# Gelu results of the expert tiles kept in PSUM, and the up products waiting for the low parts

**Profile.** How to read it: one execution, slowest core, us unless ns; L and a number is a source line. 1 busy time by engine, 2 the same in 40 slices (tenths; PEclk the granted TensorE clock), 3 DMA queues, 4 the chain that set the end, 5 groups by cost and what they waited for, 6 DMA issues and landing times. The chain is left out here.

```text
span 1091.1 us, 27394 instructions
## 1 busy us (share of the span) xinstructions
PE 1005.2 (92%) x7294; PEld 781.2 (72%) x7294; DVE 895.9 (82%) x2757; ACT 967.1 (89%) x3517; POOL 788.1 (72%) x1197
## 2 busy tenths in 40 slices
PE   5899999999999999999999999999989999999700
PEld 2478888888888888888888888888865555579600
DVE  5778889988889999888888888888766997778837
ACT  6899999999999999999999999999779999999534
POOL 6665567787877778777777777777746677777744
PEclk9899999999999999999999999999999999999955
DMA  5320000001000000000000000000044233321158
GB/s 151 103 75 14 14 19 24 23 26 32 30 25 24 26 24 14 16 19 13 16 14 16 13 17 15 18 13 16 19 115 132 93 108 107 94 88 37 47 202 270
DMA packets 53849, 57.91 MB, mean 53 GB/s; under 512 B 8108, under 2 KB 42783, under 8 KB 53700
## 3 DMA queue, kind: packets, MB, share of 16 engines
q1 hardware_dynamic: 36612, 35.11, 10.9%
q0 software_dynamic: 8640, 16.87, 4.7%
q10 hardware_dynamic: 8448, 4.20, 1.3%
HBM read 33.08 MB, written 23.97 MB: 52 GB/s over the span
## 5 line engine op out<-in xcount | busy, mean ns | idle before, releaser
L753 ACT ACTIVATE squares<-unit 128x128 f32<-128x128 f32 x1024 | 273.3, 303 | 3.8 <-PE unit L1225 3.5
L565 POOL TENSOR_TENSOR roped<-roped,rope_b 128x512 f32<-128x512 f32 x132 | 175.1, 1328 | 92.1 <-DVE rope_b L1085 90.0
L753 ACT ACTIVATION_READ_ACCUMULATOR squares<-unit 128x1 f32 x1024 | 235.2, 236 | 0.0
L1567 POOL DMA_INDIRECT y_rows<-y_out,place_y x142 | 155.2, 1093 | 52.1 <-issue 40.5
L1085 DVE TENSOR_TENSOR rope_b<-unit,sin_sb 128x512 f32<-128x512 f32 x256 | 174.1, 680 | 14.6 <-ACT squares L753 12.3
L731 ACT ACTIVATE probs<-scores,rr 128x256 f32<-128x256 f32 x256 | 124.3, 486 | 43.1 <-issue 29.5
L1046 DVE SCALAR_TENSOR_TENSOR acc<-pv,den,acc 128x128 f32<-128x128 f32 x448 | 145.5, 339 | 0.3
L1312 PEld LDWEIGHTS unit<-ident_wr,roped 128*128 128x128 f32 x1024 | 117.9, 141 | 31.7 <-ACT k_t L770 13.1
L1312 PE MATMUL unit<-ident_wr,roped 128*128 128x128 f32 x1024 | 135.3, 275 | 1.3 <-POOL roped L565 1.2
L574 POOL TENSOR_TENSOR roped<-roped,rr 128x1024 f32<-128x1024 f32 x64 | 121.5, 1899 | 13.0 <-DVE roped L1120 12.2
L594 POOL DMA_INDIRECT x_rows<-rows,place x108 | 109.1, 1010 | 22.6 <-issue 20.4
(11 more groups left out here) (304 smaller groups left out, 3050.9 us busy)
## 6 DMA issues: line engine op xcount, KB each, us to landing
shared<-y_rows SPq DMA_DIRECT2D x16, 512.0 KB, 5.6
x_all<-in_L_attn_x SPq DMA_DIRECT2D x32, 128.0 KB, 2.2
h_late<-in_L_ffn_W SPq DMA_DIRECT2D x16, 256.0 KB, 3.4
out_x<-hidden ACTq DMA_DIRECT2D x16, 256.0 KB, 3.4
rope_b<-x_rows SPq DMA_DIRECT2D x13, 258.0 KB, 2.9
tile_x<-x_rows SPq DMA_DIRECT2D x12, 258.0 KB, 3.3
y_rows<-y_out,place_y POOLq DMA_INDIRECT x142, 2.5
ga_b<-mod_dram SPq DMA_DIRECT2D x32, 64.0 KB, 3.0
```

Of the source, the lines that this page charges most:

```text
L565: pool.tensor_tensor(out=roped[parity][:, u, heads], in0=roped[parity][:, u, heads], in1=rope_b[:, u % 2, heads], op=ALU.add)\
L753: nc.scalar.activation(squares[:, c * D:(c + 1) * D], UN[0][:, c * D:(c + 1) * D], ACT.Square, accum_out=ssq[parity][:, u * H + c:u * H + ...
L1567: pool.indirect_dma_start(out=y_rows, out_offset=bass.IndirectOffsetOnAxis(ap=place_y[i % (2 * SLOTS)][:, s:s + 1], axis=0), in_=y_out[at] ...
```

**Timings so far.**

| what | value |
|---|---|
| median of 3 runs | 1093.91 us (1092.95 to 1095.8) |
| the profiled execution's own time | 1092.93 us |
| its span in the profile | 1091.1 us |
| TensorE busy over the span | 1005.2 us (92%) |
| ScalarE busy over the span | 967.1 us (89%) |
| VectorE busy over the span | 895.9 us (82%) |
| window 890 to 920 us: TensorE, ScalarE, VectorE busy | 30.00, 28.49, 24.23 of 30 us |
| window 800 to 830 us: TensorE, ScalarE, VectorE busy | 24.71, 25.57, 21.22 of 30 us |
| granted TensorE clock in both windows | 1.00 |
| Gelu, 128x512 and 128x256, mean | 687 and 487 ns |
| `hid_hi` pass over 128x1024, mean | 1061 ns |
| `hid_lo`, 128x512, mean | 692 ns |

**Task.**

```python
# ffn: inputs h (tokens x 128), W1 (8 x 128 x 512), W2 (8 x 512 x 128)
scores = softmax(inputs @ Wr + br)
weights = softmax over the top 2 of scores
hid = gelu(inputs @ W1[e] + b1[e], approximate=False)
expert_out = hid @ W2[e] + b2[e]
out = sum over e of weights[e] * expert_out[e]
x = x + gb * out
```

**Change tried.** Gelu writes its f32 result over its own input, in the PSUM bank of the up product, and not into `hidden` in SBUF. The high parts and the low parts are made from the PSUM bank. The bank is free for the next tile's up product only when the low part is made, so the up product k waits for the low part k of the tile before (`hid_split`), and not for the Gelu. Gelu's own wait for the low parts of the tile two back is gone, since `hidden` is. The last stage's sums get a buffer of their own.

```diff
-        hidden = [sb(f"hidden{k}", [P, FC, BIG]) for k in range(2)]
+        totals = sb("totals", [P, 4, BIG])
...
-        sums = [hidden[0][:, k, :].rearrange("p (g m) -> p g m", m=M) for k in range(CS)]
+        sums = [totals[:, k, :].rearrange("p (g m) -> p g m", m=M) for k in range(CS)]
...
                     def gelu(k):
                         wait(act, "up_done", FC * n + k + 1)
-                        if k == 0:
-                            wait(act, "hid_split", FC * (n - 1))
                         for one, cols in mine:
-                            nc.scalar.activation(hidden[parity][:, k, cols],
-                                                 UP[k // 2][:, (k % 2) * 512 + cols.start:(k % 2) * 512 + cols.stop],
-                                                 ACT.Gelu, bias=b_t[:, bass.ds(one * FC + k, 1)], scale=1.0 / WS)\
+                            of = UP[k // 2][:, (k % 2) * 512 + cols.start:(k % 2) * 512 + cols.stop]
+                            nc.scalar.activation(of, of, ACT.Gelu, bias=b_t[:, bass.ds(one * FC + k, 1)], scale=1.0 / WS)\
                                 .then_inc(S["gelu_done"], 1)
...
-                        nc.scalar.activation(hid_hi[n % RING][:, pair, 0:width(n)], hidden[parity][:, pair, 0:width(n)],
+                        nc.scalar.activation(hid_hi[n % RING][:, pair, 0:width(n)],
+                                             UP[k][:, :].rearrange("p (m t) -> p m t", t=512)[:, :, 0:width(n)],
                                              ACT.Copy).then_inc(S["hid_hi_done"], 1)
...
-                            nc.vector.tensor_tensor(out=hid_lo[n % RING][:, m, 0:width(n)], in0=hidden[parity][:, m, 0:width(n)],
+                            of = UP[k][:, (m % 2) * 512:(m % 2) * 512 + width(n)]
+                            nc.vector.tensor_tensor(out=hid_lo[n % RING][:, m, 0:width(n)], in0=of,
                                                     in1=hid_hi[n % RING][:, m, 0:width(n)], op=ALU.subtract)\
                                 .then_inc(S["hid_split"], 1)
...
-                        wait(pe, "gelu_done", FC * parts_to(n - 1) + len(parts(n - 1)) * (k + 1) if n else 0)
+                        wait(pe, "hid_split", FC * (n - 1) + k + 1 if n else 0)
```

**Outcome.** New time over old: 1.0040, so close to no change.

The changed kernel takes 1098.98 us (median of 9 runs, 1097.13 to 1100.82), against 1094.66 us for the kernel before in the same runs (10 runs, 1092.87 to 1096.16). The ratio is 1.0040, 95% interval 1.0030 to 1.0051: slower by some 4.3 us. The profiled execution of the changed kernel took 1100.17 us with a span of 1098.3 us, a slow one of its kind, while the profiled one of before (1092.93 us) was among the fastest of its own. So the two traces lie 7.2 us apart, more than the medians do.

What follows compares the result with a forecast made beforehand. It took TensorE to bound the expert stage (busy 30.00 of 30.00 us). Added waits of 1.8 + 0.5 = 2.3 us, some 0.5 absorbed, gave 1093.9 + 1.8 = 1095.7 us, range 1092.3 to 1099.0.

Steps and rivals of the forecast that it cites:

- the stall of the second tile: Up products of tile 1 waiting for tile 0's low parts: the forecast named no such delay and gave it no time.
- the clock: TensorE's granted clock in the expert stage: the forecast had no term for a change in it.
- the steady tiles cost nothing: Ordinary tiles of the expert stage: low parts are ready before the next tile's up products need them, so no added wait.
- low part 3 of an ordinary tile: Low parts run 891.78 to 894.38 us, next up products start at 893.57; part 3 is ready 1.1 us before product 3.
- TensorE gains nothing on the kernel before from shorter ScalarE passes: Expert stage: ScalarE may gain some 40 ns per copy from PSUM, but already keeps up, so no gain reaches TensorE.
- a Gelu 60 ns slower: Slow case: Gelu writing PSUM costs 0.24 us per tile, takes ScalarE to TensorE's pace and ends near 1098 us.
- the stall of the third tile: Third tile, turns from 816.44 us: its up product waits for low parts ready at about 818.7, 1.8 us late.
- the other tiles with routing work on VectorE: Four tiles with routing work between Gelu and low parts have no slack: 0.1 to 0.2 us each, 0.5 in all.
- the tile that the estimate took as its example: First low part starts at 886.89 us, is done at about 887.55; the up product started at 887.52, so no slack.
- some 0.5 us absorbed by waits that exist already: Of the 2.3 us of added waits in the expert stage, some 0.5 us vanish into waits already there.

**Why the prediction was right in kind and wrong in size.**

The main cause: the new wait for VectorE's low parts stalls TensorE at two tiles while the pipeline fills, 2.31 us before tile 1's up products and 1.86 us before tile 2's, and in this stretch of waits the granted TensorE clock falls to 1.2 GHz. With only the first two tiles put back the old way the kernel took 1093.68 us (0.9994 times before); with the wait alone added to the kernel before it took 1100.16 us (1.0062). The changed kernel took 1098.98 us (1.0040, 4.3 us over). The prediction was 1095.7 us with a range to 1099.0: the direction was right and the range held the time by a hair, but of 4.3 us lost it had 1.8. It gave 0.65 to a change within 0.3% and 0.28 to a loss of more; the loss was 0.4%. Two terms that its sum put at nothing failed it: the stall of the second tile, and the clock.

The stall that was left out can be seen in the kernel before, where the up products of tile 1 begin ahead of the low parts of tile 0:

```profile
810.55 0.38 PE L2106 MATMUL up<-x_hi,w_hi 128*128 128x512 f16 x1
...
812.10 1.29 DVE L1975 TENSOR_TENSOR hid_lo<-hidden,hid_hi 128x512 f16<-128x512 f32 x2
```

- **Right: the steady tiles cost nothing.** The step was that low part 3 of an ordinary tile is ready 1.1 us before product 3 of the next. From the sixth tile to the last the two traces stay 7.0 to 7.1 us apart in 24 of 31 tiles (extremes 6.78 and 7.33).
- **Right: TensorE gains nothing on the kernel before from shorter ScalarE passes** in steady tiles. They did get shorter (1061 to 1028 ns, 687 to 666 ns), and a tile still takes 6.05 us. The Trainium skill, page "ScalarE: Activation LUTs", section "Step-by-step: what each stage is for", says that ScalarE writes PSUM with less delay than SBUF; the trace agrees, since Gelu read PSUM in both kernels and lost 21 ns when its output moved there. The fear of a Gelu 60 ns slower was unfounded. Whether the shorter passes help where the pipeline fills is open: with the wait alone the kernel was slower than with the whole change, by intervals that just touch.
- **Wrong: the stall of the second tile was left out.** The sum named the third tile as the worst and gave nothing to the second. Yet tile 1's up products began at 810.55 in the kernel before, while VectorE, busy with routing work until then, made tile 0's low parts only from 812.10 on. The stall was measured at 2.31 us. Only 1.21 us of it sank into TensorE's idle 2.90 us before it transposes the rows of tile 3, because that idle time hangs on the stalled work: TensorE's routing product follows the up products of tile 1 in its order, VectorE waits for it (2.83 us in the changed kernel, none before), and `x_lo` of tile 2 (VectorE's low part of that tile's input), which ends TensorE's idle time, comes behind it. With the clock held up by 25 filler matmuls in the idle time, whose results nobody reads, `x_lo` of tile 2 was still 1.24 us late.
- **Right in size: the stall of the third tile.** 1.8 us were forecast, 1.86 measured, and its reason was VectorE's order: with the normalisation of late rows put behind the low parts the stall vanished and the kernel took 1096.49 us (1.0024) in place of 1098.98.
- **Wrong: the clock was taken as constant.** This is the larger error in the profiled execution. Behind each stall of the changed kernel the windows of its trace show a granted clock of 0.50 and matmuls 0.43 us apart in place of 0.215. With the 25 fillers the clock stayed at 1.00 from 812 to 828 us and the kernel took 1096.32 us (1.0024) in place of 1098.98 (1.0040). So the stalls proper cost some 2.6 us (0.0024 of 1094 us) and the clock the remaining 1.7 us of the medians, and 4.3 of 7.0 us in the profiled execution of the changed kernel. The intervals (1.0013 to 1.0035, 1.0030 to 1.0051) overlap at the edge, so the 1.7 us is a rough figure; but the mean granted clock of whole executions moved with it (median 0.968 in 11 executions of the changed kernel, 0.971 in 7 with the fillers). The Trainium skill, page "TensorE: Matmul & The Clock Gate", section "Wait — 56ns, not 53.3ns?", gives 426.7 ns between 512-column matmuls at 1.2 GHz and 215.7 ns at 2.4 GHz; the trace agrees, with 0.43 and 0.215 us. What the clock does at one stall is not fixed: with the wait alone it was 0.54 from 806 to 809 us, ahead of both stalls, then 1.00 behind the first and 0.50 behind the second; and with VectorE's normalisation moved it fell at 819 us although the second stall was gone.
- **Too high: the other tiles with routing work on VectorE.** Four of them were given 0.1 to 0.2 us each, 0.5 us in all. One waited, for 0.38 us, before the up products at 851.10; the tile that the estimate took as its example did not wait at all. (One more wait, 0.29 us, came at the last tile.)
- **Right in size: some 0.5 us absorbed by waits that exist already.** TensorE in the kernel before had three waits between 840 and 890 us which the changed kernel has no more:

```profile
846.31 0.39 PE L2137 MATMUL down<-hid_hi,w_hi 128*128 128x512 f16 x1 [0.66 <-ACT y_cols L1644]
...
856.02 0.63 PE L2095 MATMUL xt<-ident_wr,tile_x 128*128 128x128 f32 x4 [0.46 <-DVE x_lo L1956]
...
887.05 0.63 PE L2095 MATMUL xt<-ident_wr,rope_b 128*128 128x128 f32 x4 [0.37 <-DVE x_lo L1956]
```

The up products of tile 5 began 7.66 us behind (836.40 and 844.06), those of tile 13 7.22 us (887.52 and 894.74): 0.44 us less, with the new wait of 0.38 us counted in. So at the full clock the sum comes to 1.2 us for the second tile, 1.9 for the third (its up products were 3.15 us late with the fillers) and 0.4 to 0.5 absorbed, 2.7 us in all at the end of that trace.

**What to carry to other kernels.**

When a buffer's release moves from one engine to a later one, check the fill of the pipeline apart from its steady tiles: there the next product is right behind, nothing stands between, and side work on the releasing engine comes first in its order. Idle time ahead of an instruction absorbs a delay only if what ends that idle time does not itself hang on the delayed work. And stalls of some 2 us on TensorE in a stretch with little work can cost more than their length, since the matmuls behind them may run at half the clock: here 2.7 us for the stalls and 4.3 for the clock in one execution. Two tiles treated apart, with buffers of their own in SBUF, took the loss away (0.9994). Putting the release ahead of side work on VectorE in one step took one of the two stalls away (1.0024); doing it in both steps was not run.

**What the runs showed of the hardware.**

- The granted clock fell at different places in different profiled executions of nearly the same instruction stream: at 813 and 821 us with the change; at 806 and 820 us with the wait alone; at 806 us with the fillers; at 806 and 819 us with VectorE's normalisation moved; at 817 us, behind 2.90 us of idle time, with the first two tiles the old way; not at all in the profiled execution of before, which had the same 2.90 us. Up to 806 us these kernels run the same instructions, so the drop there, behind 1.50 us of idle time in each (1.51 in the changed kernel, where the clock stayed at 1.00), comes and goes without the change.
- The time of an execution goes with its mean granted clock. Of 25 runs of the kernel before, the 8 with a mean of 0.971 or more took 1092.2 to 1094.17 us (median 1092.96), the 15 with 0.969 took 1093.11 to 1095.28 (median 1094.37) and the 2 with 0.967 took 1095.77 and 1096.26. Where in those executions the clock fell is not recorded.
- An activation that reads and writes the same PSUM bank took no longer than one to SBUF: 666 against 687 ns at 512 columns and 464 against 487 at 256. A copy to 16 bits over two banks took 1028 ns from PSUM and 1061 from SBUF. VectorE's subtraction took 685 ns with its f32 operand in PSUM and 695 with it in SBUF.
